# Causal attention as one unrolled stream of head groups with scores, transposed exponents and split products

**Profiler page.** One profiled execution on the slowest core, in us unless ns is written; L12 is line 12 of the kernel. 1 busy time (PEld: TensorE's weight loads), 2 busy tenths in 40 slices (PEclk: granted clock), 3 DMA queues, 4 the chain that ended last, 5 costly groups with the idle time before them and its releaser, 6 DMA issues. The chain is left out here.

```text
span 3437.1 us, 47006 instructions
## 1 busy us (share of the span) xinstructions
PE 2826.6 (82%) x16018; PEld 2276.5 (66%) x16018; DVE 1927.2 (56%) x3188; ACT 1394.2 (41%) x2695; POOL 1330.7 (39%) x1019
## 2 busy tenths in 40 slices
PE   5699999999999997099937898979556899999940
PEld 4488888888888887089834565647445777777730
DVE  2467667766766763155434645546643555555544
ACT  2466666656666652044303343434222333333310
POOL 0577767766777671412041000000037222222226
PEclk8799999999999997599968999989668999999975
DMA  9111111111111111144230000000124455555436
GB/s 377 64 52 56 42 52 58 50 53 58 50 53 44 45 38 62 50 144 152 86 114 34 3 0 3 0 3 0 54 81 145 168 183 200 172 193 191 177 128 197
DMA packets 112452, 311.84 MB, mean 91 GB/s; under 512 B 15077, under 2 KB 21173, under 8 KB 105397
## 3 DMA queue, kind: packets, MB, share of 16 engines
q1 hardware_dynamic: 86836, 236.48, 19.3%
q0 software_dynamic: 25472, 73.47, 6.9%
HBM read 235.31 MB, written 74.58 MB: 90 GB/s over the span
## 5 line engine op out<-in xcount | busy, mean ns | idle before, releaser
L377 POOL TENSOR_SCALAR la_prob<-la_prob,la_rsum 128x1024 f32<-128x1024 f32 x256 | 726.5, 2850 | 328.9 <-DVE la_rsum L637 328.6
L627 DVE TENSOR_TENSOR la_pt_l<-la_ps_t,la_pt_h 128x512 fp32r<-128x512 f32 x512 | 348.7, 686 | 129.4 <-ACT la_pt_h L541 125.4
L541 ACT CAST la_pt_h<-la_ps_t 128x512 fp32r<-128x512 f32 x512 | 296.3, 588 | 219.4 <-PE la_ps_t L460 219.4
L632 DVE TENSOR_REDUCE la_nmax<-la_ps_s 128x1 f32<-128x1024 f32 x256 | 306.7, 1219 | 99.8 <-PE la_ps_s L448 99.5
L548 ACT ACTIVATE la_prob<-la_ps_s,la_nmax 128x1024 f32<-128x1024 f32 x256 | 287.0, 1121 | 155.9 <-DVE la_nmax L632 147.6
L460 PE MATMUL la_ps_t<-all_ident,la_prob 128*128 128x128 f32 x2048 | 313.4, 276 | 23.8 <-DVE la_pt_l L627 20.7
L476 PE MATMUL la_ps_o<-la_pt_h,la_kv_h 128*128 128x256 f32 x1024 | 329.6, 322 | 1.1 <-DVE la_pt_l L627 0.8
L460 PEld LDWEIGHTS la_ps_t<-all_ident,la_prob 128*128 128x128 f32 x2048 | 238.7, 141 | 88.5 <-issue 40.9
L477 PE MATMUL la_ps_o<-la_pt_l,la_kv_h 128*128 128x256 f32 x1024 | 288.5, 282 | 0.0
L478 PE MATMUL la_ps_o<-la_pt_h,la_kv_l 128*128 128x256 f32 x1024 | 288.1, 281 | 0.0
L1115 POOL TENSOR_TENSOR ex_turn<-ex_turn 128x1 f32<-128x1 f32 x40 | 21.8, 545 | 561.8 <-DVE ex_idx L1234 561.8
(11 more groups left out here) (259 smaller groups left out, 7313.6 us busy)
## 6 DMA issues: line engine op xcount, KB each, us to landing
y<-ex_y SPq DMA_DIRECT2D x184, 256.0 KB, 2.1
ex_wgu<-in_wgu SPq DMA_DIRECT2D x36, 1024.0 KB, 5.3
la_mo<-out_weights SPq DMA_DIRECT2D x32, 1024.0 KB, 4.9
ex_wd<-in_wd SPq DMA_DIRECT2D x44, 512.0 KB, 7.5
la_rec<-pair_weights SPq DMA_DIRECT2D x32, 640.0 KB, 3.9
ex_wgu<-in_wgu SPq DMA_DIRECT2D x8, 1408.0 KB, 7.3
out_weights<-fold_mo SPq DMA_DIRECT2D x16, 512.0 KB, 4.4
xn<-rt_xn SPq DMA_DIRECT2D x32, 256.0 KB, 3.0
```

The source lines that it names most:

```text
L377: pool.tensor_scalar(prob[:, v % 2, a, d, :], prob[:, v % 2, a, d, :], rsum[:, n % 8:n % 8 + 1], None, ALU.mult).then_inc(normed, 1)
L541: act.copy(pt_h[:, n % RING, :], ps_t[m % 2][:]).then_inc(turn_high, 1)
L627: dve.tensor_tensor(pt_l[:, n % RING, :], ps_t[m % 2][:], pt_h[:, n % RING, :].bitcast(F32), ALU.subtract).then_inc(turn_low, 1)
L632: dve.tensor_reduce(nmax[:, n % 8:n % 8 + 1], ps_s[a][:], AX.X, ALU.max, negate=True).then_inc(maxed, 1)
```

**Old kernel.**

| what | before |
|---|---|
| median of 3 runs | 3447.31 us (3438.53 to 3448.03) |
| the profiled execution's own time | 3438.78 us |
| its span | 3437.1 us, 47006 instructions |
| TensorE matmul busy | 2826.6 us (82%), 16018 instructions |
| VectorE busy | 1927.2 us (56%) |
| ScalarE busy | 1394.2 us (41%) |
| GpSimd busy | 1330.7 us (39%) |
| mean granted TensorE clock | 0.908 of full speed |

**Computes.**

```python
# _L1_xattn_ref, per batch b of 4: S = 512 rows, H = 512, NH = 16 heads, HD = 32
qp = layernorm(x) @ Wq.T
k, v = split(latent_kv @ Wkv_expand.T, 2)      # the first 512 rows of the context count
scores = einsum('bhqd,bhkd->bhqk', qh, kh) / sqrt(HD)
scores = where(tril, scores, min)              # causal
attn = softmax(scores)
out = einsum('bhqk,bhkd->bhqd', attn, vh)
x = x + out @ Wout.T
```

**Modification.** The stage is written anew and unrolled. The 16 groups of all batches form one stream of 64 steps, with 8 more to drain it. A step has four slots. One step computes the scores of one block of 128 queries for the four heads of a group at once, each head on its own 32 rows of the array and in its own PSUM bank, as three fp32r products (high x high, low x high, high x low). VectorE adds the mask and takes the minimum of the negated scores in one instruction; ScalarE makes exponents and their sums. Four steps later the exponents of one head are transposed, one block of keys in each slot, split by ScalarE and VectorE into a high and a low part, and weighed two slots after with three fp32r products. The sums' reciprocals are broadcast on GpSimd, transposed and multiplied in once for a group. All projections are three fp32r products as well, and their weights are split once at the start; projections, layernorm and output product of neighbouring batches are placed in slots of the stream. Score tiles are begun in slot 3 of the step ahead (a group's first in slot 0 of its own step), and the exponents of heads 0 and 1 go into that slot, those of heads 2 and 3 into the next. Everything of the stage's old per-head code is removed. The core of the diff, mostly its added lines:

```diff
--- before.py
+++ after.py
 def causal_attention(nc, t, g):
-    R3 = 3 * HD
+    GROUPS = B * NG
+    UNITS = GROUPS * TB
+    LOOPS = UNITS + 8
+    HEADS = B * H1
+    RING = 3
+    LAG = 2
+    AT = [P * st * (st + 1) // 2 for st in range(TB + 1)]
+    STEP = TB * P + HD
...
-        qs = [s.sb(f"qs{j}", [R3 + 1, S], F32R) for j in range(GH)]
-        probs = [s.sb(f"probs{j}", [P, TB, S]) for j in range(2)]
+        prob = s.sb("prob", [P, 2, GH, AT[TB]])
+        mask = s.sb("mask", [P, S])
+        pt_h, pt_l = (s.sb(f"pt_{part}", [P, RING, S], F32R) for part in "hl")
+        ps_s = [s.ps(f"ps_s{j}") for j in range(GH)]
+        ps_t = [s.ps(f"ps_t{j}") for j in range(2)]
         ps_o = [s.ps(f"ps_o{j}") for j in range(2)]
...
+        def begun(v, c):
+            if c == 0 and v % TB == 0 and v < UNITS:
+                return v
+            if c == TB - 1 and (v + 1) % TB and v + 1 < UNITS:
+                return v + 1
+            return None
+
+        def going(v, c):
+            return begun(v, c - 1) if c else begun(v - 1, TB - 1)
+
...
+            def put_pad(head):
+                gr, j = head // GH, head % GH
+                pool.wait_ge(emptied, use["v", gr] + 1)
+                if gr:
+                    pool.wait_ge(weighed, TB * (head - GH) + TB)
+                cols = slice(j * HD, (j + 1) * HD)
+                pool.tensor_copy(diagonal(pad_h)[:, j, :, :], v_h[:, :, cols]).then_inc(pad_put, 1)
+                pool.tensor_copy(diagonal(pad_l)[:, j, :, :], v_l[:, :, cols]).then_inc(pad_put, 1)
+
...
         @block.tensor
         def _(pe):
+            def three(out, wh, wl, xh, xl, start, stop):
+                pe.matmul(out, wh, xh, start=start, stop=False)
+                pe.matmul(out, wh, xl, start=False, stop=False)
+                return pe.matmul(out, wl, xh, start=False, stop=stop)
+
+            def free_bank(*which):
+                if use[which] >= 2:
+                    pe.wait_ge(emptied, use[which] - 1)
+
...
+            def project_q(gr):
+                cols = slice(gr % NG * P, (gr % NG + 1) * P)
+                free_bank("q", gr)
+                pe.wait_ge(emptied, use["h", gr // NG, TB - 1] + 1)
+                if gr == 0:
+                    pe.wait_ge(w_low, KD)
+                for k in range(KD):
+                    mm = three(bank("q", gr)[:], wq_h[:, k, cols], wq_l[:, k, cols], hqT_h[:, k, :], hqT_l[:, k, :], k == 0, k == KD - 1)
+                mm.then_inc(filled, 1)
+
...
+            def scores(v):
+                st, w = v % TB, (v % TB + 1) * P
+                pe.wait_ge(emptied, use["k", v // TB] + 1)
+                if v:
+                    pe.wait_ge(exped, GH * v)
+                cols = slice(st * P, w)
+                for part, (q, k) in enumerate(((q_h, k_h), (q_l, k_h), (q_h, k_l))):
+                    for j in range(GH):
+                        r = slice(j * HD, (j + 1) * HD)
+                        mm = pe.matmul(ps_s[j][:, 0:w], q[r, cols], k[r, 0:w], start=part == 0, stop=part == 2)
+                        if part == 2:
+                            mm.then_inc(s_made, 1)
+
+            def turn(head, c):
+                gr, j = head // GH, head % GH
+                free_bank("t", head, c)
+                pe.wait_ge(exped, GH * TB * (gr + 1))
+                for st in range(c, TB):
+                    at = AT[st] + c * P
+                    mm = pe.transpose(bank("t", head, c)[:, (st - c) * P:(st - c + 1) * P], prob[:, gr % 2, j, at:at + P], t.ident[:])
+                mm.then_inc(filled, 1)
+
+            def weigh(n):
+                head, c = n // TB, n % TB
+                gr, j = head // GH, head % GH
+                pe.wait_ge(emptied, use["t", head, c] + 1)
+                if c == 0:
+                    pe.wait_ge(pad_put, 2 * head + 2)
+                    if j == 0 and gr >= 2:
+                        pe.wait_ge(emptied, use["r", gr - 2] + 1)
+                at = j * TB * P + c * P
+                w = S - c * P
+                three(ps_o[gr % 2][:, c * P:S], pad_h[:, at:at + P], pad_l[:, at:at + P], pt_h[:, n % RING, 0:w], pt_l[:, n % RING, 0:w],
+                      j == 0 and c == 0, j == GH - 1 and c == TB - 1).then_inc(weighed, 1)
+
...
+            for v in range(LOOPS):
+                for c in range(TB):
+                    if begun(v, c) is not None:
+                        scores(begun(v, c))
+                    if q_at(v) and c == 0:
+                        project_q(v // TB + 1)
+                    if 0 <= v - TB < HEADS:
+                        turn(v - TB, c)
+                    n = TB * (v - TB) + c - LAG
+                    if 0 <= n < TB * HEADS:
+                        weigh(n)
...
         def _(act):
+            def high_t(head, c):
+                n, w = TB * head + c, S - c * P
+                act.wait_ge(filled, use["t", head, c] + 1)
+                if n >= RING:
+                    act.wait_ge(weighed, n - RING + 1)
+                act.copy(pt_h[:, n % RING, 0:w], bank("t", head, c)[:, 0:w]).then_inc(high, 1)
+
+            def exp(v, j):
+                gr, st, n = v // TB, v % TB, GH * v + j
+                w = (st + 1) * P
+                act.wait_ge(maxed, n + 1)
+                if gr >= 2:
+                    act.wait_ge(filled, use["t", GH * (gr - 2) + j, TB - 1] + 1)
+                    act.wait_ge(recip, gr - 1)
+                act.activation(prob[:, gr % 2, j, AT[st]:AT[st] + w], ps_s[j][:, 0:w], ACT.Exp, bias=nmin[:, n % 8:n % 8 + 1], scale=-1.0,
+                               accum_out=ssum[:, gr % 2, st * GH + j:st * GH + j + 1]).then_inc(exped, 1)
+
...
+            act.wait_ge(w_low, 2 * KD + 2)
+            for v in range(LOOPS):
+                if v % 16 == 11 and v // 16 + 1 < B:
+                    deviations(v // 16 + 1)
+                for c in range(TB):
+                    first, second = begun(v, c), going(v, c)
+                    if q_at(v) and c == 0:
+                        exp(v, 2)
+                        exp(v, 3)
+                        high_q(v // TB + 1)
+                    if 0 <= v - TB < HEADS:
+                        high_t(v - TB, c)
+                    if first is not None:
+                        exp(first, 0)
+                        exp(first, 1)
+                    if second is not None and not (q_at(v) and c == 0):
+                        exp(second, 2)
+                        exp(second, 3)
...
         def _(dve):
+            def low_t(head, c):
+                n, w = TB * head + c, S - c * P
+                dve.wait_ge(high, high_no["t", head, c] + 1)
+                dve.tensor_tensor(pt_l[:, n % RING, 0:w], bank("t", head, c)[:, 0:w], pt_h[:, n % RING, 0:w].bitcast(F32), ALU.subtract).then_inc(emptied, 1)
+
+            def smallest(v, j):
+                w, n = (v % TB + 1) * P, GH * v + j
+                dve.wait_ge(s_made, n + 1)
+                dve.tensor_tensor_reduce(out=ps_s[j][:, 0:w], in0=ps_s[j][:, 0:w], in1=mask[:, S - w:S], scale=1.0, scalar=-NEG,
+                                         op0=ALU.add, op1=ALU.min, accum_out=nmin[:, n % 8:n % 8 + 1]).then_inc(maxed, 1)
+
...
+                for c in range(TB):
+                    first, second = begun(v, c), going(v, c)
+                    if first is not None:
+                        smallest(first, 0)
+                        smallest(first, 1)
+                    if second is not None:
+                        smallest(second, 2)
+                        smallest(second, 3)
+                    if q_at(v) and c == 0:
+                        low_q(v // TB + 1)
+                    if 0 <= v - TB < HEADS:
+                        low_t(v - TB, c)
...
```

More of the change, by code:

```diff
@@ L1385, in causal_attention @@
-        block = s.block()
[L1386 to L1411, removed]
+        hq = [s.sb(f"hq{j}", [P, D]) for j in range(2)]
+        hqT_h, hqT_l = (s.sb(f"hqT_{part}", [P, KD, S], F32R) for part in "hl")
+        q_h, q_l, k_h, k_l = (s.sb(n, [P, S], F32R) for n in ("q_h", "q_l", "k_h", "k_l"))
+        v_h, v_l = (s.sb(f"v_{part}", [P, TB, P], F32R) for part in "hl")
@@ new lines, in causal_attention @@
+        pad_h, pad_l = (s.sb(f"pad_{part}", [P, GH * STEP], F32R) for part in "hl")
+        prob = s.sb("prob", [P, 2, GH, AT[TB]])
+        nmin, ssum, rec = s.sb("nmin", [P, 8]), s.sb("ssum", [P, 2, TB * GH]), s.sb("rec", [P, TB * GH])
+        rows = s.sb("rows", [P, TB, P])
+        mask = s.sb("mask", [P, S])
+        pt_h, pt_l = (s.sb(f"pt_{part}", [P, RING, S], F32R) for part in "hl")
+        oT = s.sb("oT", [P, S])
+        oT_h, oT_l = (s.sb(f"oT_{part}", [P, NG, S], F32R) for part in "hl")
@@ new lines, in causal_attention, with q_at, v_at, k_at @@
+        block = s.block()
+        def begun(v, c):
[6 more added lines that the diff above has]
+            return begun(v, c - 1) if c else begun(v - 1, TB - 1)
+        def q_at(v):
+            return v % TB == 3 and v + 1 < UNITS
+        def v_at(v, c):
```

(189 more changed lines are left out.)

354 lines of the change are left out of this document (104 added, 250 removed).

**Estimate beforehand.** TensorE's stream, with its weight loads and handoffs, was taken to bound the attention stage: 433 + 16 + 20 + 35 = 504 us against 640, about 136 off 3447. Forecast 3312 us, 8 times in 10 between 3250 and 3390.

**After the run.** New time over old: 0.9705, so faster.

The median fell from 3447.41 to 3344.21 us: the ratio to the kernel before is 0.9705, with a 95% interval from 0.9688 to 0.9722, about 102 us. (Both medians are of four executions; the 3447.31 us further up are the median of three of them.) The stage was 640 us long; now its first load is issued at 1805.5 us and its last addition to x ends at 2347 us, 542 us later. The stages behind it begin about 96 us earlier, and the span is 98 us shorter (3339.2 against 3437.1 us), so nothing was given back behind the change.

What follows compares the result with a forecast made beforehand.

Steps and rivals of the forecast that it cites:

- one opening, one filling and one draining: Attention stage, outside the matmuls: 16 us for the opening, 20 for splitting weights, 35 for filling and draining the stream.
- the latent attention's 148 ns a matmul: New attention stage on TensorE: 2928 matmuls at the pace of the latent attention, 2928 x 0.148 = 433 us.
- the splits would hide behind TensorE: Transposed exponents: with two transpose banks, a ring of three and a two-slot lag, handoffs should mostly hide behind TensorE.
- the forecast of 3312 us: Whole kernel: 3312 us, about 136 off 3447, 8 times in 10 between 3250 and 3390; faster 0.90.
- 504 were forecast: Length of the attention stage: 433 + 16 + 20 + 35 = 504 us, against 640 before.
- VectorE's 340 us of work as slack: VectorE in the new stage: about 5.3 us a step, 340 us in 64 steps, staying under TensorE's 433.
- 2928, more than before: TensorE in the new stage: 768 score, 640 transpose, 768 weighing, 496 group and 256 batch matmuls, against 2432 before.
- the prediction's rival: TensorE keeps 211 ns a matmul: 618 plus 71 is 689 us for the stage, kernel 3496 us; slower 0.07.
- ScalarE's 270 us: ScalarE in the new stage: at 598 and 588 ns it needs about 270 us.

**Why the prediction was right in the time, and wrong in what sets it.**

**The main cause of the measured gain is that the serial ends of the batches are gone.** Before, a batch took 158.0 us, of which 37 lay between its first output addition and the next batch's first scores, with one engine after another at work; in the stream a full batch takes 129.2 us with all of that inside. With the stream drained at the end of every batch the kernel took 3391.9 us against 3344.2, and a batch 143.5: 46 us of the 102, by the ratios, are the overlap across batches. The rest is read from traces and has no run of its own. The kernel with the drained stream is 53 us shorter in the stage than the old one: 32 in the three boundaries (26.6 us each in place of 37.4, from the second batch to the third), 10 in the opening up to the first scores (26.9 against 37.4), 9 in the heads of all four batches, 2 in the last output. A head as such got no cheaper: 7.1 us in the old batch, 8.1 a step in the stream. The prediction had no term for this. It counted matmuls and paid one opening, one filling and one draining for the whole stage, although TensorE's idle time before (86 us of 640, but only 4 of 110 inside the heads) lay mostly outside the heads.

**The prediction let TensorE's stream bound the new stage, at the latent attention's 148 ns a matmul, 433 us in all.** That step failed. The steady part ran at 173 ns. With two of three weighing products left out, 512 of 2928 matmuls, the kernel took 3341.6 us: no change beyond the intervals, where 148 ns each would have given 76 us. TensorE waited longer instead, and its granted clock fell from 0.94 to 0.84. In the first group of the last batch, where the clock stayed at 0.93 against 1.00, 136 matmuls took 25.3 us and 168 had taken 25.2; TensorE's idle time in it grew from 3.2 to 6.0 us. Nor is the mix of widths to blame: counted from the rows of the two traces, a matmul has about 310 columns in the latent attention and 280 in the stream.

**It took for granted that the splits would hide behind TensorE.** They don't quite. Cutting VectorE's split to 8 columns gave 23 us, cutting ScalarE's cast 13, both together 32 (3310.4 us, with most of the weighed sum left out), at 160 ns a matmul.

**That the time came so near the forecast of 3312 us is partly luck.** At 148 ns the 2506 matmuls of the steady part would take 371 us; they took 433, 62 more. Against that, 71 us were allowed for the opening, the filling and the draining beyond their matmuls, and those stretches took 46 (109 us, less 425 matmuls at 148 ns), 25 less. The two errors partly cancel, and the stage came out at 542 us where 504 were forecast.

**The rest of the pace is open.** The 148 ns were measured at a granted clock of 1.00 with TensorE 97% busy; the stream with both splits short ran at 0.95 with 88%. The trace shows where the time goes, though no run tests it. The first group of the second batch takes 25.2 us for 168 matmuls at a clock of 1.00, 150 ns each, and with both splits short 22.5 us, 133 ns each. The third group, into which the layernorm for the next batch is placed, takes 33.9 us for 169 at 0.85. There VectorE makes the layernorm's statistics (2.46 us) ahead of the minima and the split of the next slot, TensorE waits 3.5 us for a split and, after ScalarE's change of tables for the standard deviation, 3.3 us for the next queries, and its granted clock is down after each wait (0.50 from 2024.6 to 2030.2 us, 0.54 from 2036.7 to 2040.4). What it would bring to place this work elsewhere, and how much of it is the clock, no run separates.

**The order in VectorE's program was not in the sum at all, and without it nearly the whole gain is gone.** The change puts the minima of the score tiles ahead of the split of the turned exponents in each slot. With that order alone turned round the kernel took 3432.5 us, 90 us more by the ratios: VectorE then waited for ScalarE's cast (102.9 us of 400, against 36.2) and ScalarE for the minima (83.6 against 22.5). The prediction took VectorE's 340 us of work as slack; its work was 325 us, but here it stood waiting for one item while the next lay ready behind it.

**Two sizes were read wrongly.** The count "2928, more than before" compared unlike things: the old trace records each fp32 product as two matmuls (the 64 products of the output projection stand as 128). Four such products took 3.44 us in the old trace, 0.86 each; three fp32r products of 512 columns at full clock took 3 x 0.233 = 0.70 us in the output projection of the kernel with drained batches (12 in 2.80 us). So replacing one by the other cost nothing. For the same reason the prediction's rival, that TensorE keeps the old 211 ns for each of 2928 matmuls and the kernel ends slower, stood on the wrong unit. And ScalarE's 270 us were 295: the exponents with their sums took 144.5 us, where the exponents alone had taken 105.0, and the reading of the sums was left out.

**What to carry to other kernels.**

Before counting instructions, find what is serial around the loop: here the serial ends of four batches made up most of the gain, while a step of heads got no cheaper. When engines hand tiles round a ring, remove work from one of them only after asking who waits; 17% fewer matmuls gave nothing that could be measured, and the order of two items in one engine's program gave 90 us. Put work whose input is already there ahead of work that waits for a neighbour in the same slot.

**What the runs showed of the hardware that was not expected.**

An fp32 matmul of 512 columns took 0.86 us, an fp32r one 0.233, so three fp32r products beat one fp32. The Trainium skill, "FP8 and Floating Point Precision", section "TensorE Precision Notes", says that true fp32 makes four passes through the array; the trace agrees, 0.86 / 0.233 = 3.7.

Four score matmuls on 32 rows each run side by side. In the changed kernel's trace, in order of time:

```profile
2065.46 0.40 PE L1579 MATMUL ca_ps_s<-ca_k_h,ca_q_l 32*128 32x512 f32 x4
...
2065.69 0.41 PE L1579 MATMUL ca_ps_s<-ca_k_l,ca_q_h 32*128 32x512 f32 x4
```

A set of four with 512 columns follows the last after 0.23 us, the time of a single 512-column matmul.

An accumulated result is read out by an instruction of its own, 202 ns on ScalarE and 142 ns on VectorE in the mean, whose record overlaps those beside it. And the layernorm makes ScalarE change its table twice a batch, 1283 ns each time, 8 loads in the stage, 6 of them for the three later batches.
